# Heads' outputs transposed by the tensor engine, more tiles of x loaded early, and the row maximum ahead of the queries' evacuation

### What is the reference?

```python
xn = _layernorm(x, axis=-1)
s = _L0_attn_ref(xn, Wq, bq, Wk, bk, Wv, bv, Wo, bo)   # 16 heads of 64, 2 KV heads, window 256
g = _silu(_L0_ffn_ref(xn, gate_w, expert_w))           # xn + (expert chosen by argmax) @ xn, 8 experts
x = x + s * g                                          # x: (2, 8192, 1024) float32
```

### What does the change do?

The DMA transposes of `O` go; the tensor engine transposes each window's four 128-column blocks three windows later, and ScalarE copies them from PSUM into `OT`. The layout of the x and g tiles in `W` is moved, so that 13 tiles of x instead of 10 are loaded ahead of the wait for the scatters, and 3 instead of 6 between the loads of g. On VectorE, heads' outputs and row maximum now come ahead of `q_out` in their step. The first chunk's expert number is read before the second chunk's transposes.

```diff
-        x_t = [W[:, (t + 4) % 16 * 2048:((t + 4) % 16 + 1) * 2048].bitcast(F32) for t in range(NT)]
-        g_t = [W[:, 32768 + t * 1024:32768 + (t + 1) * 1024] for t in range(NT)]
+        x_t = [W[:, 8192 + t * 2048:8192 + (t + 1) * 2048].bitcast(F32) for t in range(NT)]
+        g_t = [W[:, (t + 40) % 48 * 1024:((t + 40) % 48 + 1) * 1024] for t in range(NT)]
...
+            if i == 0 and 0 <= u - 3 < NW:
+                piece["o", u - 3] = len(piece)
...
-            def transpose_heads(w):
-                E.wait_ge(s_oev, 2 * w + 2)
-                if w >= 2:
-                    E.wait_ge(s_ot[w % 2], 16 * (w // 2))
-                E.dma_start_transpose(out=OT[:, w * 512:(w + 1) * 512].rearrange("p (c q) -> p c q", c=4),
-                                      in_=O[w]).then_inc(s_ot[w % 2], 16)
...
-                for w in (2 * T - 2, 2 * T - 1):
-                    if 0 <= w < NW:
-                        transpose_heads(w)
...
-            for t in range(10):
+            for t in range(13):
                 if t % 4 == 0:
                     E.wait_ge(s_z, 17 + t // 4)
                 load_xt(t)
...
             for t in range(NT):
                 load_gt(t)
-                if 4 <= t < 10:
-                    load_xt(t + 6)
+                if 3 <= t < 6:
+                    load_xt(t + 10)
...
+            def heads_transposes(w):
+                n = piece["o", w]
+                E.wait_ge(s_oev, 2 * w + 2)
+                E.wait_ge(*copied(n - 2))
+                for c in range(4):
+                    ins = E.transpose(psT[:, bank(n) + c * 128:bank(n) + (c + 1) * 128], O[w][:, c * 128:(c + 1) * 128], id_bf)
                 ins.then_inc(s_tr, 1)
...
                 if i % 2 == 0 and 0 <= u - 2 < NW:
                     weighted(u - 2, i // 2)
+                if i == 0 and 0 <= u - 3 < NW:
+                    heads_transposes(u - 3)
...
+                if T == 16 and s == 5:
+                    E.wait_ge(s_gidx, 1)
+                    chosen = load_choice(0)
                 if T == 16 and s in (3, 5):
                     ffn_transposes((s - 3) // 2)
 
-            E.wait_ge(s_gidx, 1)
-            chosen = load_choice(0)
...
-                if s == 0 and 1 <= T < NT:
-                    q_out(T, 1)
-                if s == 6 and 0 <= T + 1 < NT:
-                    q_out(T + 1, 0)
                 if i == 1 and 0 <= u - 2 < NW:
                     heads_out(u - 2, 0)
                 if i == 3 and 0 <= u - 2 < NW:
                     heads_out(u - 2, 1)
                 if 0 <= u < NW:
                     row_max(u, i)
+                if s == 0 and 1 <= T < NT:
+                    q_out(T, 1)
+                if s == 6 and T + 1 < NT:
+                    q_out(T + 1, 0)
...
+            def heads_copy(w):
+                n = piece["o", w]
+                E.wait_ge(s_tr, n + 1)
+                E.copy(out=OT[:, w * 512:(w + 1) * 512], in_=psT[:, bank(n):bank(n) + 512]).then_inc(s_tb[n % 2], 1)
...
+                if i == 1 and 0 <= u - 3 < NW:
+                    heads_copy(u - 3)
                 if i >= 2 and 0 <= u - 1 < NW:
                     probs_out(u - 1, i - 1)
                 if 0 <= u < NW:
```

More of the change, by code:

```diff
@@ L181, in build_program @@
         s_oev = sem("s_oev")
-        s_ot = [sem("s_ot0"), sem("s_ot1")]
         s_oh = sem("s_oh")
@@ L217, in build_program @@
                 piece["x", T + 3] = len(piece)
+            if i == 0 and 0 <= u - 3 < NW:
+                piece["o", u - 3] = len(piece)
             if i >= 1 and 0 <= u - 1 < NW:
                 piece["p", u - 1, i - 1] = len(piece)
-        for c in range(NS):
+            if T == 16 and s in (3, 5):
+                piece["f", (s - 3) // 2] = len(piece)
+        piece["o", NW - 1] = len(piece)
+        for c in range(2, NS):
             piece["f", c] = len(piece)
@@ L473, in probs_transposes @@
                 ins.then_inc(s_tr, 1)
+            def heads_transposes(w):
[4 more added lines that the diff above has]
+                    ins = E.transpose(psT[:, bank(n) + c * 128:bank(n) + (c + 1) * 128], O[w][:, c * 128:(c + 1) * 128], id_bf)
+                ins.then_inc(s_tr, 1)
             def weighted(w, g):
@@ L560, in o_proj @@
                     E.wait_ge(s_wo_in, 16 * HB)
-                    E.wait_ge(s_ot[0], 16 * NT)
-                    E.wait_ge(s_ot[1], 16 * NT)
+                    E.wait_ge(*copied(piece["o", NW - 2]))
+                    E.wait_ge(*copied(piece["o", NW - 1]))
                 if t == 1:
@@ L619, in tensor_program @@
                     chosen = load_choice(c + 1)
+                if c == 1:
+                    heads_transposes(NW - 1)
                 if 1 <= c < NS - 1:
@@ L1026, in scalar_program @@
             for c in range(NS):
+                if c == 1:
+                    heads_copy(NW - 1)
                 ffn_silu(c)
```

### What does the profiler show before the change?

How to read it: one execution, slowest core, us unless ns; L and a number is a source line. 1 busy time by engine, 2 the same in 40 slices (tenths; PEclk the granted TensorE clock), 3 DMA queues, 4 the chain that set the end, 5 groups by cost and what they waited for, 6 DMA issues and landing times.

```text
span 431.4 us, 11695 instructions; the slowest of 8 cores (419.0 to 431.4 us)
## 1 busy us (share of the span) xinstructions
PE 350.0 (81%) x3978; PEld 242.3 (56%) x3994; DVE 292.9 (68%) x521; ACT 205.5 (48%) x438; POOL 176.4 (41%) x128
## 2 busy tenths in 40 slices
PE   0547898788888788889887755899999999999990
PEld 0536676667776666667765534555555554445440
DVE  2546888788889588888898983444455353376386
ACT  1544777777787487777876554132222222000000
POOL 0024445315443353154432213056664622096384
PEclk9979999999999899999999985899999999999996
DMA  7980695994988949949798289348994579899974
GB/s 203 331 316 26 113 161 125 162 205 90 166 142 157 208 55 177 192 112 167 131 146 113 27 137 186 95 130 170 197 231 147 87 166 318 290 296 314 317 291 195
DMA packets 43721, 76.48 MB, mean 177 GB/s; under 512 B 19985, under 2 KB 20114, under 8 KB 43026
## 3 DMA queue, kind: packets, MB, share of 16 engines
q0 software_dynamic: 13152, 30.94, 39.4%
q1 hardware_dynamic: 27776, 36.22, 33.6%
q10 hardware_dynamic: 2738, 8.59, 5.7%
HBM read 71.80 MB, written 18.61 MB: 210 GB/s over the span
## 4 chain that ended last, share of the span: by engine, by line
PE 49%; DMA 13%; DVE 12%; issue 10%; ACT 9%; SPq 3%; DVEq 2%; another core or an unknown queue 1%; ACTq 0%; POOLq 0%
PE psA L551 18%; PE psB L441 10%; ACT PP L979 8%; PE psP L472 7%; DMA W<-g_d 6%; DVE nmx L672 6%; DMA W<-wq 5%; PE psA L455 4%; PE psP L526 3%; DMA g_d<-VO,QX 2%; PE psB L494 2%; PE psB L489 1%; PE psB L424 1%; PE psB L419 1%; SPq L296 1%
## 5 line engine op out<-in xcount | busy, mean ns | idle before, releaser
L979 ACT ACTIVATE PP<-psA,nmx 128x288 bf16<-128x288 f32 x256 | 112.9, 502 | 49.6 <-DVE nmx L672 48.6
L672 DVE TENSOR_REDUCE nmx<-psA 128x2 f32<-128x576 f32 x128 | 94.6, 749 | 12.7 <-PE psA L460 12.3
L321 POOL TENSOR_SCALAR QX<-X,stats,rstd 128x1024 bf16<-128x1024 f32 x14 | 52.9, 3781 | 111.1 <-ACT rstd L956 111.1
L551 PE MATMUL psA<-W,QX 128*128 x357 | 82.1, 379 | 1.7 <-issue 1.1
L441 PE MATMUL psB<-QX,W 128*128 128x128 bf16 x1024 | 69.5, 223 | 8.8 <-DVE W L652 4.8
L441 PEld LDWEIGHTS psB<-QX,W 128*128 128x128 bf16 x1024 | 61.0, 100 | 10.7 <-issue 10.6
L989 ACT COPY PP<-psP 128x768 bf16<-128x768 bf16 x64 | 52.0, 812 | 23.5 <-PE psP L472 19.8
L455 PE MATMUL psA<-KV,QX 64*128 64x288 bf16 x256 | 38.7, 294 | 25.2 <-ACT PP L979 22.8
L551 PEld LDWEIGHTS psA<-W,QX 128*128 128x128 bf16 x368 | 35.2, 98 | 39.1 <-issue 1.0
L472 PE MATMUL psP<-c_bf,PP 128*128 128x128 bf16 x576 | 51.0, 227 | 5.0 <-ACT PP L979 4.1
L393 POOL TENSOR_TENSOR W<-W 128x1024 f32<-128x1024 f32 x15 | 35.2, 2357 | 23.6 <-DVE W L837 23.5
(11 more groups left out here) (127 smaller groups left out, 481.1 us busy)
## 6 DMA issues: line engine op xcount, KB each, us to landing
W<-expert_t POOLq DMA_DIRECT2D x8, 2048.0 KB
W<-x_halo SPq DMA_DIRECT2D x20, 512.0 KB, 14.6
y<-W ACTq DMA_DIRECT2D x15, 512.0 KB, 9.2
X<-x_halo SPq DMA_DIRECT2D x14, 512.0 KB, 8.5
W<-wq SPq DMA_DIRECT2D x4, 1024.0 KB, 17.6
xn_d<-QX SPq DMA_DIRECT2D x16, 256.0 KB, 4.9
W<-g_d SPq DMA_DIRECT2D x16, 256.0 KB, 18.5
PP<-wo POOLq DMA_DIRECT2D x8, 256.0 KB
```

The source lines that it names most:

```text
L321: E.tensor_scalar(out=xnbf[ch % 2], in0=x_ch[ch], scalar1=stats2[:, (ch % 2) * 2:(ch % 2) * 2 + 1], scalar2=rstd[:, ch % 2:ch % 2 + 1], op ...
L551: ins = E.matmul(z[:, half * 512:half * 512 + 512], xT[c % 2][:, hb * 128:(hb + 1) * 128], w, start=(hb == 0), stop=(hb == HB - 1))
L672: E.reduce_max(nmx[:, (k % 4) * 2:(k % 4) * 2 + 2], psA[:, at:at + 1024].rearrange("p (a b) -> p a b", a=2)[:, :, 0:288], axis=AX, negate= ...
L979: ins = E.activation(out=P[w % 2][:, g * 1152 + i * 288:g * 1152 + (i + 1) * 288], in_=psA[:, at + g * 512:at + g * 512 + 288], func=AF.Ex ...
```

### What were the times without the change?

| what | value |
|---|---|
| time before, median of 3 | 432.07 us (430.55 to 433.55) |
| profiled execution, its own time | 432.99 us |
| its span on the slowest core | 431.4 us |
| PE / DVE / ACT / POOL busy | 81% / 68% / 48% / 41% |
| 94.35 to 230 us (attention): PE / DVE / ACT busy | 115.41 / 114.83 / 102.15 of 135.65 us |
| 274 to 363 us (experts): PE busy | 88.19 of 89 us |
| 384.8 to 412.1 us (end): DMA share, PE busy | 1.01, 26.42 of 27.3 us |

### What was expected?

The prediction took attention to be bound by the tensor engine, VectorE and ScalarE taking turns, about 13.6 us per tile, none with much slack. Sum: 432 + 11 + 2 - 2 - 4, near 439 us, range 425 to 449.

### Did it help?

The kernel now needs 4.1% more time.

The kernel after takes 450.38 us (median of 4, 448.54 to 451.01) against 432.56 us before (median of 4): ratio 1.0411, 95% interval 1.0361 to 1.046. It is 17.8 us slower. The prediction was slower too, but with 439 us and a range up to 449. In some executions, whatever the kernel, the cores of one die run longer at a lower granted clock; ratios and intervals leave these out, and four of the five executions of the kernel with VectorE's order put back (experiment 1) are such.

The account below looks back on a forecast made before the run.

Parts of the forecast that it names:

- that term: Attention, row maximum ahead of the queries' evacuation: projection starts about 0.8 us later; 0.4 to 1.2 us per period, 11 lost.
- The offset: Attention, next tile's start: one maximum comes about 0.4 us earlier, but VectorE's next maximum later.
- the swap: Attention on VectorE, row maximum ahead of the queries' evacuation: 0.7 us per period likeliest, about 11 us lost over 15 periods.
- The end of the kernel: Loads of g and output projection: three fewer loads of x among those of g save queue time, 4 us gained.
- the delay of the first g: End of the kernel: three more loads of x ahead delay the first g; no separate size given.
- The heads' transposes: Attention: four transposes add about 0.25 us twice a period, a copy takes about 0.6; about 2 us lost in all.
- 2 us of DMA stalls returned: DMA queues: DMA transposes disappear from a busy set of queues, which may return 2 us of stalls.
- The way to a faster kernel that the prediction named: Attention: stall absorbed, earlier maximum feeds ScalarE sooner, leaving the tail's gain alone, 426 us; chance of faster by over 1% 0.30.
- the tail's gain: End of the kernel: 4 us gained from three fewer loads of x among those of g.

Follow-up runs that it names:

- experiment 1: The kernel after with VectorE's order alone put back, the queries' evacuation ahead of the row maximum: 441.0 us (median of 5), no interval for its ratio.

### Why was the prediction right in direction and wrong in size?

**The main cause.** The loss is the new order on VectorE: the row maximum ahead of the queries' evacuation. (The heads' outputs stand in other steps than `q_out`, so the maximum alone passes it.) With that order alone changed in the kernel before, the kernel took 447.05 us against 433.89 on the same chip (ratio 1.0332, 1.0279 to 1.0386); with it alone put back in the changed kernel, the start of the expert stage returned from 284.9 to 270.6 us (270.8 before the change). In the traces VectorE starts these instructions in the order of its program, so the evacuation now stands behind a maximum for which the scores have yet to be made: its input was there at 101.72 us, the maximum started at 102.09 and the evacuation at 102.76. The tensor engine needs the evacuation to reuse the accumulators for the second half of the projection, and stops for 0.8 us in every period; this mechanism was forecast. The Trainium skill, "TensorE: Matmul & The Clock Gate", section "Architectural detail: the array is 16× 32×32, not 1× 128×128", calls the queues of ScalarE and VectorE strict FIFOs. These three times agree with it.

**The size of that term.** The prediction put 0.4 to 1.2 us per period with 0.7 likeliest, 11 us in all over 15 periods. Measured: the median period went from 13.63 us to 14.83, 1.2 us more, the top of that span, and the start of the experts moved by 14 us. The figure per period was too small for two reasons. By the prediction's own rows the evacuation's end moves from 98.69 to 99.7 us, and the projection's start with it: 1.0 us, where it says 0.8, which is the tensor engine's idle time alone. And it let the maximum that comes 0.4 us earlier at the next tile's start (step 0) offset part of the stall, although it named the later next maximum. The offset paid nothing: what the chain needs next is that following maximum, which stands on VectorE behind the evacuation and the copy of the normalized x. With the swap at step 6 alone, the period was 14.57 us, so the stall costs 0.94 us there, and the swap at step 0 adds 0.26 instead of giving any back. That 15 times 1.2 us would be 18 and not 14 has its reason in longer periods, of which both kernels have some: over fourteen periods they come to about 8 us above the median before and 5 after, so the mean period rose by 0.99 us only.

**The end of the kernel.** This is the larger error of the sum. The prediction counted 4 us of gain from three tiles of x moved out from among the loads of g, and named the delay of the first g as a lesser loss. The sign was wrong: from the start of the last expert matmul to the end it took 70.4 us in the mean, against 65.9. DMA engines were busy without a break (share 0.99 to 1.02 in every 8 us from 368 to 400 us on the slowest core), and with three more tiles of 512 KB ahead of the scatters the first g was used 6.7 us after its issue instead of 3.4. The output projection stopped at its fifth tile, whose accumulators the first g sets free: 5.5 us in the mean instead of 1.3. With that stop the granted clock fell to its lower level on all eight cores, and the fifth tile took 5.23 us on the slowest where the next took 3.45; the projection's busy time rose from 55.5 to 57.5 us in the mean. The hoped-for gain was there but small: behind the last matmul the kernel took 7.1 us instead of 8.8. So 4.2 and 2.0 us lost and 1.7 won make the 4.5. VectorE's waits that the change removed, 14.9 us in seven, were no measure of it, since the tensor engine had waited only 1.3 us in the mean for VectorE. With ten tiles ahead again in the changed kernel the end took 67.2 us. The whole time did not part those two kernels (447.62 against 450.38 us, with overlapping intervals), so the size rests on the traces, where all three kernels with 13 tiles ahead took 70.2 to 70.4 us for the end and all four with ten 65.5 to 67.2.

**The heads' transposes.** Forecast as 2 us lost and 2 us of DMA stalls returned, net nothing; no row stood behind the 2 us returned. With nothing but them, the layout and the expert's number left of the change, the kernel took 434.88 us against 431.92, ratio 1.0078 (1.0028 to 1.0129), a small loss. The shortest periods stayed at 13.63 us: there the four transposes (0.39 us) and the copy on ScalarE (0.57 us) fell into waits, as predicted. Longer periods were more frequent, and the tensor engine's stops that the prediction hoped to win back from the DMA did not go away (5.5 us per core against 3.4); whether the transposes cause them stays open. The DMA's transposes had stood on the chain of no core of the kernel before, so nothing was to be gained by removing them. The Trainium skill, "VectorE: DVE Perf Modes", section "Rules for kernel authors", advises the tensor engine for a 128×128 transpose when the result may go to PSUM. Here that choice gained nothing.

**The sum.** Forecast: 11 + 2 - 2 - 4, 7 us. Measured 17.8 us: about 14 from the swap and about 4.5 from the end, by the traces, with the heads' transposes between nothing and 3 us; the terms measured singly add up to a little more than the whole. Of the 11 us between forecast and result, the end's wrong sign makes 8.5 and the swap's size 3. The way to a faster kernel that the prediction named, a stall that is absorbed and an earlier maximum that feeds ScalarE, did not happen; its 426 us were also more than the tail's gain alone, which from 432 us gives 428.

### What carries over to other kernels?

Before an instruction is moved ahead on an in-order engine, look at what its operand waits for and at who waits for the one it passes: a maximum whose scores were still being made was put ahead of an evacuation that was ready and that the busiest engine needed. A gain in earliness counts only if the very next step on the chain starts earlier. When loads are moved forward in a stretch where the DMA engines are full, ask which first tile comes late by it; the sum of one engine's waits is no measure of what can be won. And look at the granted clock behind a stop: here 4.2 us more of waiting cost another 2.0 us in matmuls at the lower clock.

### What did the runs show that was not expected?

The tensor engine's stops for nothing that the profile shows come to 3.4 us per core from 42 to 222 us in the kernel before, between 1.1 and 6.4 us from core to core; they did not fall when 17,407 DMA packets went away with the transposes (43,721 to 26,314) and VectorE kept its old order: 4.1 us with 13 tiles of x ahead, 5.5 with ten. With the new order they are fewer, 1.6 us in the kernel after and 1.0 with the order alone changed and the DMA's transposes kept. Fewer stops fit the swap's 14 us, where 15 periods of 1.2 us would be 18. What makes them stays open.
